# Four-layer decoder block on one core: the order of the expert layers' chunks, of the recurrent layer's GpSimd work, of the group statistics and of the dummy products

### Which function is being tuned?

```python
def _L2_ffn_ref(x, Wr, Wg, Wu, Wd, Sg, Su, Sd):          # _L0_ffn_ref is alike: 8 experts, TOP_K = 6
    shared = silu(xf @ Sg) * (xf @ Su) @ Sd
    probs = softmax(xf @ Wr, axis=-1)
    topk_p, topk_i = jax.lax.top_k(probs, K)              # 16 experts, K = 2, 64 hidden units each
    cw = jnp.zeros((T, n_exp)).at[jnp.arange(T)[:, None], topk_i].add(topk_p)
    # summed over the experts:
    y = silu(xf @ wg) * (xf @ wu) @ wd;  acc = acc + y * c[:, None]
    return routed + shared

def _L2_xattn_ref(q, k, v, igate_w, igate_b, fgate_w, fgate_b, norm_w):   # recurrent layer, 8 heads of 16
    gate_in = concatenate([q, k, v], axis=-1)
    ...
    qk = einsum('bhsd,bhtd->bhst', qh, kh) / sqrt(dh)
    C = qk * D                                            # D: decays from the gates
    normalizer = maximum(abs(sum(C, axis=-1, keepdims=True)), exp(-max_log_D))
    h = einsum('bhst,bhtd->bhsd', C / (normalizer + EPS_BACKEND), vh)
    h_norm = (h - mean) / sqrt(var + EPS_NORM)            # per head
    ...
x = x + _L1_ffn_ref(_layernorm(x), ...)                   # quantised
x = x + _L2_xattn_ref(_layernorm(x), ctx_1024, ctx_1024, ...)
x = x + _L2_ffn_ref(_layernorm(x), ...)
```

### What does the change do?

- The shared expert is the first chunk of an expert layer's first group and stays the last of the second; the routed chunks of the first group come one later. The second group's normalisation, transposes, router and routing weights are moved to other places among the chunks.
- In the first expert layer the weights are turned (`weights_t(0)`) ahead of the second chunk's products, and the third chunk's products are issued in the attention's tail. In the second, `weights_t(0)` stands ahead of the second chunk's products too.
- The recurrent layer's masked queries are all made ahead of its tiles into a buffer of eight; GpSimd's order in a tile becomes head deviation, then residual deviation; TensorE's and GpSimd's loops are written out.
- The group statistics have a buffer for each group. The quantised layer's down products take the order of the list in the diff.
- The second tile's queries of the later attentions are issued ahead of the last two down products of the expert layer before.
- Dummy products (`keep_warm`) go from 14 to 22 and 0 to 4 ahead of the recurrent layer, and 12 and 6 are added at its end.

```diff
 class Moe:
-        self.r1 = [3, 2][m]
+        self.r1 = [4, 3][m]
+        self.n1 = [3, 1][m]
+    def is_shared(self, q):
+        return q in (0, 2 * self.chunks - 1)
     def r(self, q):
         g, c = divmod(q, self.chunks)
-        return self.r0 + g * self.routed + c
+        return self.r0 + g * self.routed + (max(c - 1, 0) if g == 0 else c)
+    def shared_ahead(self, q):
+        return 2 * self.m + (q > 0)
+    def weights(self, q):
+        g, c = divmod(q, self.chunks)
+        return self.routed if self.is_shared(q) else c - 1 if g == 0 else c
...
-        mv4 = sb("mean_var_group", [P, GT, 2])
+        mv4 = sb("mean_var_group", [P, 2, GT, 2])
...
-        QM = lay(0, [2, 2, P])
+        QM = lay(9, [NT, 2, P])
...
             def recurrent():   # GpSimd
                 def body(T):
-                    if not T.last:
-                        prep(T, 1)
+                    if not T.first:
+                        head_rstd(T, -1)
                     if T.has_two_before:
                         rstd_of(5, T, -2)
-                    if not T.first:
-                        head_rstd(T, -1)
-                pool.wait_ge(S["mxt_evac"], C + 6)
                 pool.wait_ge(rec_const, 3)
-                prep(Tile(0))
-                tiles(pool, body, steps, 4, lead=2)
+                for gq in range(2):
+                    pool.wait_ge(S["mxt_evac"], C + 5 + gq)
+                    for t in range(GT * gq, GT * gq + GT):
+                        prep(t)
+                all_tiles(body)
...
             def stats_group(layer, gq):   # VectorE
-                if layer or gq:
-                    dve.wait_ge(rstd_ready, NT * layer + GT * gq)
+                if layer:
+                    dve.wait_ge(rstd_ready, NT * layer)
...
             def attention(a, beside=None):   # TensorE
                     scores(Tile(0))
+                    if a > 0:
+                        xt(Tile(0), 2)
+                        q(Tile(0), 1)
...
                     back(T)
                     if beside:
+                        beside.weights_t(0)
                         beside.gate_up(1)
                     ot(T)
                     if beside:
-                        beside.weights_t(0)
+                        beside.gate_up(2)
                     y(T)
...
             def moe(m):   # TensorE
-                        if q == m.chunks:
-                            weights_t(1)
-                        if m.m == 1 or q >= 2:
+                        if q == 1 and m.m == 1:
+                            weights_t(0)
+                        if m.m == 1 or q >= 3:
                             gate_up(q)
+                        if q == m.chunks:
+                            weights_t(1)
                         if q == m.r1:
                             router(1)
-                        if q == 1 and m.m == 1:
-                            weights_t(0)
...
             def quantised():   # TensorE
-                for c in range(HQ):
+                for c, gq in ((0, 0), (0, 1), (1, 0), (2, 0), (1, 1), (2, 1)):
...
             def recurrent():   # TensorE
-                    keep_warm(SC[0], [14, 0][gq])
+                    keep_warm(SC[0], [22, 4][gq])
...
-                tiles(pe, body, lead=2)
+                all_tiles(body)
+                keep_warm(SC[0], 12)
                 back(Tile(7))
                 moe_xt_group(moes[1], 0)
+                keep_warm(SC[0], 6)
```

More of the change, by code:

```diff
@@ L156, in build @@
         mv = sb("mean_var", [P, 2, 2])
-        mv4 = sb("mean_var_group", [P, GT, 2])
-        bst4 = sb("bn_stat_group", [P, GT, 6])
-        vareps4 = sb("var_eps_group", [P, GT, 1])
+        mv4 = sb("mean_var_group", [P, 2, GT, 2])
+        bst4 = sb("bn_stat_group", [P, 2, GT, 6])
+        vareps4 = sb("var_eps_group", [P, 2, GT, 1])
         mean = sb("mean", [P, NT, 1])
@@ L479, in rstd_group @@
                 pool.wait_ge(var_ready, NT * layer + GT * gq + GT)
-                steps.mark(g.tensor_tensor(vareps4[:, :, :], mv4[:, :, 1:2], epsc[:, :].unsqueeze(2).to_broadcast([P, GT, 1]), ALU.add))
-                steps.mark(g.tensor_copy(mean[:, ts, :], mv4[:, :, 0:1]))
+                steps.mark(g.tensor_tensor(vareps4[:, gq], mv4[:, gq, :, 1:2], epsc[:, :].unsqueeze(2).to_broadcast([P, GT, 1]), ALU.add))
+                steps.mark(g.tensor_copy(mean[:, ts, :], mv4[:, gq, :, 0:1]))
                 steps.settle()
-                g.tensor_tensor(rstd[:, ts, :], vareps4[:, :, :], halfc[:, :].unsqueeze(2).to_broadcast([P, GT, 1]),
+                g.tensor_tensor(rstd[:, ts, :], vareps4[:, gq], halfc[:, :].unsqueeze(2).to_broadcast([P, GT, 1]),
                                 ALU.pow).then_inc(rstd_ready, GT)
@@ L577, in moe @@
                 for q in range(2 * m.chunks):
-                    gq, c = divmod(q, m.chunks)
-                    if c < m.routed:
+                    if not m.is_shared(q):
                         Q, r = m.q0 + q, m.r(q)
@@ L611, in recurrent, with prep @@
             def recurrent():
[L612 to L619, removed]
+                def prep(t):
+                    qt = XT[:, t // GT, t % GT * P:(t % GT + 1) * P].unsqueeze(1).to_broadcast([P, 2, P])
+                    g.tensor_tensor(QM[:, t], qt, pair[:, :].unsqueeze(2).to_broadcast([P, 2, P]),
                                     ALU.mult).then_inc(S["qm_ready"], 1)
@@ L799, in run @@
                         beside.silu(0)
+                        beside.wt(0)
                         beside.silu(1)
                     ot(Tile(7))
-                    if beside:
-                        beside.wt(0)
                     if a == 1:
@@ L827, in silu @@
                     act.wait_ge(S["hu_ready"], C + m.r(q - 1) if q else C + m.r0)
-                    act.wait_ge(S["shared_ready"], C + 2 * m.m + (q - 1) // m.chunks if q else C + 2 * m.m)
+                    act.wait_ge(S["shared_ready"], C + (m.shared_ahead(q - 1) if q else 2 * m.m))
                     s.activation(HS[:, Q % 2, :], SC[Q % 2][:, :], ACT.Silu).then_inc(S["silu_done"], 1)
@@ L837, in run @@
                             xt_group(1)
+                        if q == 1 and m.m == 1:
+                            wt(0)
                         if m.m == 1 or q >= 2:
@@ L841, in run @@
                             router_exp(1)
-                        if q == 1 and m.m == 1:
-                            wt(0)
-                        if q == m.chunks - 1:
+                        if q == m.chunks:
                             wt(1)
@@ L1067, in stats_group @@
                     dve.wait_ge(x_new, NT * (layer - 1) + GT * gq + GT)
-                if layer or gq:
-                    dve.wait_ge(rstd_ready, NT * layer + GT * gq)
+                if layer:
+                    dve.wait_ge(rstd_ready, NT * layer)
                 for t in range(GT):
-                    steps.mark(v.bn_stats(bst4[:, t, :], X[:, GT * gq + t, :]))
+                    steps.mark(v.bn_stats(bst4[:, gq, t, :], X[:, GT * gq + t, :]))
                 steps.settle()
                 for t in range(GT):
-                    ins = v.bn_aggr(mv4[:, t, :], bst4[:, t, :])
+                    ins = v.bn_aggr(mv4[:, gq, t, :], bst4[:, gq, t, :])
                 ins.then_inc(var_ready, GT)
@@ L1650, in gate_up @@
                     dve.wait_ge(S["silu_done"], C + Q + 1)
-                    if q % m.chunks < m.routed:
+                    if not m.is_shared(q):
                         dve.wait_ge(S["h_ready"], C + r - 1)
@@ L1665, in run @@
                     for q in range(2 * m.chunks):
-                        if q == m.r1:
+                        if q == m.n1:
                             norm_group(1)
@@ L1935, in run @@
                         turn_four([CTX[:, t, :] for t in range(4, 8)])
-                    xt(Tile(0), 2)
-                    q(Tile(0), 1)
                     if a == 0:
+                        xt(Tile(0), 2)
+                        q(Tile(0), 1)
                         pe.wait_ge(su_evac, 4)
@@ L1994, in gate_up @@
                     Q, (gq, c) = m.q0 + q, divmod(q, m.chunks)
+                    w = m.weights(q)
                     if q >= 2:
[L1997 to L2000, removed]
+                        pe.wait_ge(S["hu_ready"], C + m.r(q - 1))
+                        pe.wait_ge(S["shared_ready"], C + m.shared_ahead(q - 1))
+                    mm(SC[Q % 2][:, :], Wg[m.m][:, w * P:(w + 1) * P], XT[:, gq, :], start=True, stop=True)
+                    mm(PT[Q % 2][:, :], Wu[m.m][:, w * P:(w + 1) * P], XT[:, gq, :], start=True, stop=True).then_inc(S["gu_done"], 1)
                 def down(q):
                     Q, (gq, c) = m.q0 + q, divmod(q, m.chunks)
-                    if c < m.routed:
+                    if m.is_shared(q):
+                        pe.wait_ge(S["shared_ready"], C + G0 + gq + 1)
+                    else:
                         pe.wait_ge(S["h_ready"], C + m.r(q) + 1)
-                    else:
```

(20 more changed lines are left out.)

### Where does the old version spend its time?

How to read it: one execution, slowest core, us unless ns; L and a number is a source line. 1 busy time by engine, 2 the same in 40 slices (tenths; PEclk the granted TensorE clock), 3 DMA queues, 4 the chain that set the end, 5 groups by cost and what they waited for, 6 DMA issues and landing times.

```text
span 437.7 us, 8773 instructions
## 1 busy us (share of the span) xinstructions
PE 353.4 (81%) x2918; PEld 235.7 (54%) x2918; DVE 284.4 (65%) x805; ACT 206.3 (47%) x418; POOL 176.3 (40%) x333
## 2 busy tenths in 40 slices
PE   6899978699689967858979866488999789858955
PEld 5455644466456546338968333345666556546443
DVE  3567766277778755788545666765265677758763
ACT  2255654153346542893304955134222446554675
POOL 3526742328555521062021265435368266624000
PEclk9999999699999996987979988789999999998985
DMA  6870000421000000000000000027282000000001
GB/s 164 215 163 1 1 1 4 96 51 45 3 1 2 1 1 2 1 0 1 0 1 1 1 0 1 2 36 142 27 156 27 0 1 2 3 2 0 0 0 51
DMA packets 20248, 13.24 MB, mean 30 GB/s; under 512 B 8409, under 2 KB 17006, under 8 KB 20206
## 3 DMA queue, kind: packets, MB, share of 16 engines
q1 hardware_dynamic: 20206, 12.70, 13.7%
HBM read 5.88 MB, written 0.52 MB: 15 GB/s over the span
## 4 chain that ended last, share of the span: by engine, by line
PE 41%; DVE 13%; ACT 10%; issue 9%; POOL 5%; DMA 1%; POOLq 0%; SPq 0%; DVEq 0%; ACTq 0%
PE bank_nat L1999 5%; PE bank_nat L2000 5%; PE bank_nat L1848 4%; PE bank_nat L1822 4%; PE bank L1866 3%; ACT arena L744 3%; PE bank L2011 3%; PE bank_skq L2011 2%; POOL h_rstd L625 2%; PE bank_nat L1713 1%; PE bank L2056 1%; PE bank_nat L2097 1%; DMA w_by_row<-w_top_t 1%; DVE q_tok_max L1516 1%; DVE xn L1081 1%
## 5 line engine op out<-in xcount | busy, mean ns | idle before, releaser
L1516 DVE TENSOR_REDUCE q_tok_max<-bank_nat 128x8 f32<-128x1024 f32 x48 | 56.5, 1218 | 13.3 <-PE bank_nat L1822 13.2
L584 POOL TENSOR_TENSOR arena<-arena,w_by_row 128x512 f32<-128x512 f32 x24 | 31.2, 1303 | 36.5 <-DMA w_by_row<-w_top_t 13.2
L1653 DVE TENSOR_TENSOR arena<-arena,bank_nat 128x512 f32<-128x512 f32 x24 | 16.5, 686 | 34.8 <-ACT arena L829 20.5
L829 ACT ACTIVATE arena<-bank_nat 128x512 f32<-128x512 f32 x28 | 16.7, 598 | 41.5 <-PE bank_nat L2000 41.4
L1822 PE MATMUL bank_nat<-arena,q_feat 32*128 32x512 f32 x192 | 28.3, 658 | 8.6 <-ACT arena L744 6.4
L1999 PE MATMUL bank_nat<-xn_group_feat,w_gate 128*128 128x512 f32 x56 | 30.8, 634 | 0.0
L744 ACT ACTIVATE arena<-bank_nat 128x1024 f32<-128x1024 f32 x24 | 24.6, 1025 | 12.7 <-PE bank_skq L1848 12.7
L2000 PE MATMUL bank_nat<-xn_group_feat,w_up 128*128 128x512 f32 x56 | 30.1, 621 | 0.0
L1848 PE MATMUL bank_nat<-arena 32*128 32x256 f32 x192 | 27.2, 399 | 2.5 <-DVE q_tok_max L1516 2.5
L517 POOL TENSOR_TENSOR arena<-k_feat,headmask 128x512 f32<-128x512 f32 x24 | 25.0, 1042 | 8.4 <-PE bank_nat L1822 6.1
L470 POOL TENSOR_TENSOR var_eps<-mean_var,eps_col 128x1 f32<-128x1 f32 x32 | 6.2, 192 | 54.8 <-DVE mean_var L1054 37.4
(11 more groups left out here) (347 smaller groups left out, 915.2 us busy)
## 6 DMA issues: line engine op xcount, KB each, us to landing
w_by_row<-w_top_t SPq DMA_DIRECT2D x24, 256.0 KB, 4.6
x_res<-in_x_dram SPq DMA_DIRECT2D x2, 256.0 KB, 3.2
ctx_tok<-in_ctx_dram SPq DMA_DIRECT2D x2, 256.0 KB, 3.5
t_nat<-in_L_ffn_w_dram SPq DMA_DIRECT2D x2, 256.0 KB
w_gate<-in_L_ffn_Wg_dram SPq DMA_DIRECT2D x1, 512.0 KB, 4.2
w_up<-in_L_ffn_Wu_dram SPq DMA_DIRECT2D x1, 512.0 KB, 5.1
w_down<-in_L_ffn_Wd_dram SPq DMA_DIRECT2D x1, 512.0 KB, 4.2
w_gate<-in_L_ffn_w_gate_dram SPq DMA_DIRECT2D x1, 256.0 KB, 3.3
```

The costliest lines, as they stand in the source:

```text
L584: g.tensor_tensor(H[:, Q % 2, :], HU[:, r % 2, :], WB[:, r % WB_SLOTS, :], ALU.mult).then_inc(S["h_ready"], 1)
L1516: v.tensor_reduce(top, sc, AX.X, ALU.max).then_inc(S["max_ready"], 1)
```

### How fast was the old version?

| What | before |
|---|---|
| Time, median of 3 runs | 438.68 us (438.34 to 444.32) |
| The profiled execution: own time, and span of its profile | 439.53 us, 437.7 us |
| Busy: PE, DVE, ACT, POOL | 353.4, 284.4, 206.3, 176.3 us |
| Chain that ended last: PE, DVE, ACT, issue, POOL | 41%, 13%, 10%, 9%, 5% |
| First expert layer's first routed down product, second one's | 80.42, 296.99 us |
| Head normalisers of tiles 0 to 7 start | 248.94, 254.41, 259.88, 265.34, 270.80, 276.26, 281.32, 286.39 us |

### What was expected?

TensorE bounds the expert layers, a VectorE-GpSimd recurrence the recurrent layer, with waits through short serial steps around them. Gains 4.5 + 5.2 + 1.8 + 4 + 1.5 + 1.5 = 18.5, less 2.3: 438.7 - 16.2 = 422.5 us, range 416 to 430.

### Faster or slower?

Run time went down by 3.3%.

The changed kernel takes 426.89 us (median of 4 runs, 422.31 to 427.33) beside 438.51 before (median with a fourth run of it); the ratio over the runs is 0.9674 with a 95% interval of 0.9613 to 0.9736, and the quotient of the two medians, 0.9735, lies at that interval's upper end. The profiled execution of the whole change took 427.33 us, its span is 425.5 us, 12.2 less than the 437.7 before.

The account below looks back on a forecast made before the run.

Parts of the forecast that it names:

- The recurrent loop: Recurrent layer: head deviation ahead of the residual's on GpSimd, masking out of its loop; 0.9 us a tile, 4.5 us.
- The hand-over: Into the recurrent layer: second group's statistics skip the first group's 1.03 us step, first output a block earlier; 1.5 us.
- The expert layers: Both expert layers: 5.2 us from waits filled, 1.8 from weights turned sooner, 4 from full clock, before queries and deduction.
- One chunk more in the wait: Each expert layer: shared chunk first lets one more chunk fit while routing weights travel; 2.6 us each, 5.2 together.
- The clock: Each expert layer: half clock follows TensorE's idle stretch; filling it or dummies give back about 2 us each, 4 together.
- The earlier transfer: Each expert layer: weights turned ahead of the second chunk's products start their transfer about 0.9 us earlier; 1.8 us together.
- The late second group: Expert layers: second group's weights, turned one chunk's products later, may come late; 2.3 us taken off the gain.
- The second tile's queries ahead of the last down products: End of the expert layers: issuing these queries before the last expert products saves 1.5 us for both attentions.
- the strongest way to slower: About 30 half-clock dummies delay ready products, late second-group weights drop both expert layers' clock; near 444 us, slower given 0.02.

### Why the forecast's direction held and its sum for the expert layers did not

The kernel became 11.6 us faster by the medians (438.51 to 426.89); 422.5 had been forecast, 16.2 less than 438.7. The main causes, by size, are the second expert layer (4.09 us of the span), where one chunk more is done while the routing weights travel, GpSimd's order in the recurrent layer (3.20 at that layer's end) and the hand-over into it (2.27). Another 1.66 us of the profile's 12.2 stand at the start, and four variants of the changed kernel with the same start show none of it (63.57 to 64.04 us, 63.92 before): that is scatter, and luck.

- **The recurrent loop, forecast 4.5 us.** The step was that the residual's deviation stands ahead of the heads' deviation on GpSimd and costs 0.9 us a tile. That held: with the old order alone put back into the changed kernel the normalisers stand 5.38 us apart instead of 4.55, so the order is worth 0.83 a tile, and the kernel takes 431.3 us. The recurrent layer's part alone made the kernel before take 435.25 beside 440.32. Only 3.20 us arrived at the transposes of the next layer, because twelve dummies, run for 4.52 us, stood in front of them: without these and the six behind them the transposes start 1.27 us sooner (0.52 us behind the seventh normaliser instead of 1.79). 3.20 + 1.27 = 4.47 meets the forecast closely, in part by luck: the seventh normaliser itself came 5.28 us sooner after the first one, and the transposes, which had started 0.30 us ahead of it in the kernel before, start 0.52 us behind it even without the dummies. Without the dummies the clock is at 0.50 behind the transposes, and the time is the same (426.67).
- **The hand-over, forecast 1.5 us, measured 2.27.** The step was that the second group's statistics no longer wait for GpSimd's step for the first group, and that the first group's output comes a block earlier. It held: the first group's normalisation starts 2.14 us behind the last down product instead of 4.09. The forecast allowed for the dummies; they were dearer than need be: with 14 and 0 instead of 22 and 4 the stage is 2.29 us shorter still and the clock stays at 1.00. So the statistics and the order of the down products, which no run took apart, carry the whole gain of 4.56 us, of which 1.72 is the clock (the first group's gates' products take 1.97 us instead of 3.69); the added dummies took half of it.
- **The expert layers, forecast 10.2 us in all (5.2 + 1.8 + 4 + 1.5 - 2.3), measured 0.72 + 4.09 = 4.8.** This is where the forecast was too large, mostly in the first layer, which gained 0.72 where half of the forecast would be 5.1.
  - *One chunk more in the wait, 2.6 us each:* held. In the second layer the first routed down product came 14.16 us behind the transposes instead of 15.97, with one chunk's 2.61 us already done. In the first layer, where the clock was full, it came 16.23 us behind them instead of 16.50, again with one chunk more done (from the run without the recurrent layer's end dummies).
  - *The clock, 2 us each, is the step that failed in the first layer.* The forecast took the half-clock stretch at 81 to 85 us for the result of the idle stretch ahead of it. With that idle time filled, the clock was at half from 66 to 73 and from 108 to 115 us instead. The table below shows what this cost. In the second layer the clock did come back (1.00 where it was 0.50), at the dummies' price above: without the dummies that layer's stage takes 72.67 us instead of 71.76, so they gave 0.91 there and took 1.27 ahead of it. The Trainium skill ("TensorE: Matmul & The Clock Gate", A second HAM failure mode: psum-queue depth-cycling) tells of a kernel in which short idle times between groups of products make the clock alternate. The traces agree that it goes down and up again within one layer, but no run here shows what decides the place: from the transposes to 107 us TensorE was busy 37.02 of 44.00 us with the expert layers' part alone, and its clock stayed full behind that; without the recurrent layer's end dummies it was busy 36.92 of 44.10 us, and the clock fell to 0.54.
  - *The earlier transfer, 0.9 us each.* In the first layer it brought little. Counted from the transposes, and without the end's dummies, whose first layer has a full clock up to there, the weights were sent 9.85 us behind them instead of 11.25, but GpSimd's first routed product came only 0.36 us sooner (14.82, 15.18): ahead of it in GpSimd's program stands the deviation of the attention's last tile, whose statistics now come from a product behind two chunks' products (GpSimd waited 2.69 us for them). In the profiled execution of the whole change, with its half-clock stretch at 66 us, the weights were sent at 11.59 and that product started at 16.84, later than before. In the second layer TensorE no longer waits ahead of the first routed down product (1.19 us before).
  - *The late second group, 2.3 us off for both layers:* right in kind. In the second layer TensorE stood 1.03 us at the second group's first routed chunk; with the weights turned one chunk's products sooner it doesn't stand, and that stage is 1.29 us shorter. The Trainium skill ("DMA: Bandwidth & Descriptors", Rules for kernel authors) has the rule: issue early, compute, wait late. The traces agree: the transfer, 5.13 us, stands on the chain of the whole change, and not on the chain of the run that sent it sooner.
  - *The second tile's queries ahead of the last down products, 1.5 us for both:* 0.94 in the second layer, where the first two score products stand 4.04 us apart instead of 4.98. In the first layer the half-clock stretch covered it (6.71, 5.17 before); with GpSimd's old order put back, where the clock is full at that place, they stand 4.03 us apart.
- **What the forecast called the strongest way to slower**, added dummies at half clock ahead of ready products and late weights, was there in part: 2.29 us ahead of the recurrent layer (those dummies ran at full clock) and 1.29 in the second expert layer by the runs that took them away. It didn't outweigh the rest.

The first expert layer's stage, from its transposes to the fourth tile's score products, by where its clock was at half:

| Kernel | stretches at half clock, us | stage, us |
|---|---|---|
| before | 80 to 87 | 65.40 |
| expert layers' part alone (without the second tile's queries) | none | 60.97 |
| whole change with GpSimd's old order in the recurrent layer | 67 to 74 | 61.80 |
| whole change without the recurrent layer's end dummies | 108 to 114 | 62.66 |
| whole change with the second layer's weights sooner; with fewer dummies | 107 to 114; 108 to 115 | 62.57; 62.67 |
| whole change, profiled execution | 66 to 73, 108 to 115 | 64.68 |

The last four rows run the same instructions in this stage, and differ by up to 2.9 us as the half-clock stretches differ. Where the clock stays full the first layer's part is worth 65.40 - 60.97 = 4.43 us against the kernel before with its one stretch; the profiled execution shows 0.72 of it.

The expert layers' part alone made the kernel before 4 us faster (435.98 beside 440.32), the recurrent layer's part 5 us; no run had the hand-over's part or the queries alone. That the 1.66 us at the start are scatter is read from other runs of the same start. What sets the places of the half-clock stretches stays open.

### What carries over to other kernels?

When an engine works for two chains in one program, put the step that the loop's recurrence waits for ahead of the one that has slack; 0.83 us a tile came from exchanging two small steps. Filling a wait pays by the work that fits into it, but look at what the moved work now stands in front of, on every in-order engine: here a late last tile left 0.36 us of a transfer sent 1.40 us sooner. Size dummy products to the idle time that is left after the change; the twelve past it, at 4.91 us for 22 about 2.7 us of work, cost their stage 2.29. And compare a stage over several runs before a gain in it is put down to the clock: here one stage with the same instructions took 61.80 to 64.68 us.

### What did the runs show of the hardware?

The granted clock fell in different places in kernels whose instructions up to there are the same: in the first expert layer at 66 to 73 and 108 to 115 us in the whole change, at 107.8 to 114.5 us alone without the dummies at the recurrent layer's end, and at 67 to 74 us alone with GpSimd's old order in the recurrent layer. The layer's first gate and up products took 2.05 and 1.92 us at half clock, 1.10 and 1.02 at full clock. The whole change's four runs spread over 5 us; the fastest, 422.31 us, had a mean clock of 0.955, the profiled one, 427.33, had 0.931. An elementwise power on GpSimd is dear for its size: 1.65 us for 128x8 and 0.56 for 128x1.
